# A residual mixture of experts and a GRU solved by turns: the reset gate kept over two of seven turns, x added by VectorE, and the first guess scanned in the next tile

### Which function is being tuned?

```python
def step(h, xs):                       # _L1_cond_ref, for each of 2048 positions
    xzt, xrt, xht = xs                 # x @ W_z, x @ W_r, x @ W
    z = jax.nn.sigmoid(xzt + h @ U_z + vz)
    r = jax.nn.sigmoid(xrt + h @ U_r + vr)
    hh = jnp.tanh(xht + r * h @ U + vh)
    h_new = (1.0 - z) * h + z * hh
    return (h_new, h_new)

x = x + _L0_cond_ref(x, cond, ...)     # shared expert + top-2 of 8 experts, / 3
x = x + _L1_cond_ref(cond, x, ...)     # the GRU above; x is (2, 2048, 512)
```

### Which lines change?

The reset gate is computed in turns 0, 2, 3, 4 and 5 only; turn 1 uses that of turn 0 and turn 6 that of turn 5, so that TensorE's total and seed, ScalarE's sigmoid and, in turn 6, one of VectorE's two operations (the step of r*h is now r times the step of h) fall away in these two. In them r*h is made right behind each stream's scan. x is added to the states by VectorE in the next chunk's turn 0, not by GpSimd; the change for the check is taken in turn 2, not 1. The squares of both streams are one operation, in turns 0, 4, 5 and 6. `left` holds the sum of both streams, with bounds B times as large. In `input_shares` the guess of tile i is scanned after block 3 of tile i+1, and stored after that tile's first share.

```diff
+RESETS = (0, 2, 3, 4, 5)
...
-BOUNDS = [KD * CH * x * x for x in [2e-3] * FINE + [1e-6]]
+BOUNDS = [B * KD * CH * x * x for x in [2e-3] * FINE + [1e-6]]
...
+                def store_guess(i):
+                    sp.wait_ge(guessed, i + 1)
+                    for q in range(PER_TILE):
+                        sp.dma_start(g.guess[i, q], guess[:, :, q * CH:(q + 1) * CH]).then_inc(guess_stored, 16)
...
-                    sp.wait_ge(guessed, i + 1)
-                    for q in range(PER_TILE):
-                        sp.dma_start(g.guess[i, q], guess[:, :, q * CH:(q + 1) * CH]).then_inc(guess_stored, 16)
+                        if c == 0 and i >= 1:
+                            store_guess(i - 1)
+                store_guess(TILES - 1)
...
+                def guess_states(i):
+                    dve.wait_ge(gates_done, 3 * (i + 1))
...
+                        if n == 3 and i >= 1:
+                            guess_states(i - 1)
...
+                guess_states(TILES - 1)
...
-        steps = sb("steps", [P, FINE, 2, KD, CH], F16)
+        steps = ctx.enter_context(nc.sbuf_tensor("steps", [P, FINE, B, 2, KD, CH], F16))
...
-                    total(0, R, r_sum)
-                    total(0, Z, z_sum)
-                    total(1, R, r_sum)
-                    if k < EXACT:
-                        seed(1, C, 0)
-                    if k == EXACT + 1:
-                        low(1, C, n)
-                        low(1, Z, n)
-                    if ahead:
-                        seed(0, R)
-                    total(0, C, c_sum)
-                    total(1, Z, z_sum)
-                    if ahead:
-                        seed(0, Z)
-                        seed(1, R)
-                    total(1, C, c_sum)
+                    if k in RESETS:
+                        total(0, R, r_sum)
+                        total(0, Z, z_sum)
+                        total(1, R, r_sum)
+                        if k < EXACT:
+                            seed(1, C, 0)
+                        if k == EXACT + 1:
+                            low(1, C, n)
+                            low(1, Z, n)
+                        if reset_next:
+                            seed(0, R)
+                        total(0, C, c_sum)
+                        total(1, Z, z_sum)
+                        if ahead:
+                            seed(0, Z)
+                        if reset_next:
+                            seed(1, R)
+                        total(1, C, c_sum)
+                    else:
+                        if reset_next:
+                            seed(0, R)
+                        total(0, Z, z_sum)
+                        if k < EXACT:
+                            seed(1, C, 0)
+                        total(0, C, c_sum)
+                        if reset_next:
+                            seed(1, R)
+                        total(1, Z, z_sum)
+                        if ahead:
+                            seed(0, Z)
+                        total(1, C, c_sum)
...
+                def square_change(count):
                     for b in streams:
                         act.wait_ge(change_done[b], count)
-                        nc.scalar.activation(square[b][:, FINE, 0], change[b][:], ACT.Square,
-                                             accum_out=g.left[:, FINE, b, bass.ds(count - 1, 1)]
-                                             ).then_inc(change_squared[b], 1)
+                    nc.scalar.activation(square[:, FINE, :, 0], change[:], ACT.Square,
+                                         accum_out=g.left[:, FINE, bass.ds(count - 1, 1)]).then_inc(change_squared, 1)
+
+                def square_steps(c, k):
+                    for b in streams:
+                        act.wait_ge(rh_step_done[b], c * FINE + k - EXACT)
+                    nc.scalar.activation(square[:, k - EXACT - 1], steps[:, k - EXACT - 1], ACT.Square,
+                                         accum_out=g.left[:, k - EXACT - 1, bass.ds(c, 1)]).then_inc(squared, 1)
...
+                    if k == 0 and followed:
+                        square_steps(c - 1, EXACT + 2)
                     if k == 1 and followed:
-                        end(c)
+                        keep_y(c)
+                    if k == EXACT + 1 and followed:
+                        square_steps(c - 1, EXACT + 3)
+                    if k == EXACT + 2 and followed:
+                        square_change(c)
+                    if k == TURNS - 1:
+                        square_steps(c, EXACT + 1)
...
+                def add_x(count):
+                    for b in streams:
+                        dve.wait_ge(x_add_loaded[b], 16 * count)
+                        dve.wait_ge(y_turn_done[b], count)
+                        nc.vector.tensor_tensor(y[b][:], x_add[b][:], after(state(b, TURNS - 1)), ALU.add
+                                                ).then_inc(y_done[b], 1)
...
+                    def reset_states(b, k):
+                        if k in RESETS:
+                            dve.wait_ge(r_done[b], resets(c, k))
                         if k == 0:
                             nc.vector.tensor_tensor(rh16[b][:], r16[b][:], guess[b][:], ALU.mult).then_inc(rh_done[b], 1)
                         elif k <= EXACT:
+                            dve.wait_ge(h_done[b], c * TURNS + k)
                             nc.vector.tensor_tensor(rh16[b][:], r16[b][:], before(h16[b]), ALU.mult
                                                     ).then_inc(rh_done[b], 1)
-                        else:
+                        elif k in RESETS:
                             nc.vector.tensor_tensor(product(b, k)[:], r[b][:], before(state(b, k - 1)), ALU.mult
                                                     ).then_inc(rh_made[b], 1)
-                            dve.wait_ge(rh_made[b], c * FINE + k - EXACT)
-                            if followed:
-
-                                dve.wait_ge(squared[b], c * FINE + k - EXACT - FINE)
+                            dve.wait_ge(rh_made[b], c * (FINE - 1) + k - EXACT)
                             nc.vector.tensor_tensor(rh_step(b, k), product(b, k)[:],
                                                     rh16[b][:] if k == EXACT + 1 else product(b, k - 1)[:],
                                                     ALU.subtract).then_inc(rh_step_done[b], 1)
-                    if k == 1 and followed:
+                        else:
+                            dve.wait_ge(h_step_done[b], c * FINE + k - EXACT)
+                            nc.vector.tensor_tensor(rh_step(b, k), r[b][:], h_step(b, k), ALU.mult
+                                                    ).then_inc(rh_step_done[b], 1)
+
+                    if k in RESETS:
+                        for b in streams:
+                            reset_states(b, k)
+                    if k == 0 and followed:
+                        add_x(c)
+                    if k == EXACT - 1 and followed:
                         changed(c)
...
+                        if k + 1 < TURNS and k + 1 not in RESETS:
+                            reset_states(b, k + 1)
 
                 all_chunks(dve, turn)
+                add_x(CHUNKS)
...
```

More of the change, by code:

```diff
@@ L1005, in split @@
                     ins.then_inc(x_split, 1)
+                def guess_states(i):
+                    dve.wait_ge(gates_done, 3 * (i + 1))
+                    nc.vector.tensor_tensor(timed(gain0), z0[:], timed(gain0), ALU.mult).then_inc(gain_done, 1)
+                    if i % (TILES // B) == 0:
+                        nc.vector.memset(gain0[:, :, 0:1], 0.0).then_inc(begun, 1)
+                    else:
+                        nc.vector.tensor_copy(gain0[:, :, 0:1], guess[:, :, TILE:TILE + 1]).then_inc(begun, 1)
+                    dve.wait_ge(gain_done, i + 1)
+                    dve.wait_ge(begun, i + 1)
+                    if i >= 1:
+                        dve.wait_ge(guess_stored, 16 * PER_TILE * i)
+                    flat = lambda t: t[:].rearrange("p k t -> p (k t)")
+                    nc.vector.tensor_tensor_scan(flat(guess), flat(keep0), flat(gain0), 0.0, ALU.mult, ALU.add
+                                                 ).then_inc(guessed, 1)
                 split_w(0)
@@ L1070, in gru @@
         h16, keep16, gain16 = [sb(n, long, F16) for n in ("h16", "keep16", "gain16")]
-        steps = sb("steps", [P, FINE, 2, KD, CH], F16)
+        steps = ctx.enter_context(nc.sbuf_tensor("steps", [P, FINE, B, 2, KD, CH], F16))
         h_fine, rh_fine = sb("h_fine", flat, F16), sb("rh_fine", flat, F16)
-        change, square = sb("change", flat), sb("square", [P, CHECKS, 2, KD, CH], F16)
+        change = ctx.enter_context(nc.sbuf_tensor("change", [P, B, KD, CH], F32))
+        square = ctx.enter_context(nc.sbuf_tensor("square", [P, CHECKS, B, 2, KD, CH], F16))
         y, y_rows = sb("y", flat), sb("y_rows", [P, D])
@@ L1087, in gru @@
         h_fine_done, rh_fine_done = sem("h_fine_done"), sem("rh_fine_done")
```

(114 more changed lines are left out.)

### Where does the old version spend its time?

How to read it: one execution, slowest core, us unless ns; L and a number is a source line. 1 busy time by engine, 2 the same in 40 slices (tenths; PEclk the granted TensorE clock), 3 DMA queues, 4 the chain that set the end, 5 groups by cost and what they waited for, 6 DMA issues and landing times. The chain is left out here.

```text
span 2273.4 us, 45335 instructions
## 1 busy us (share of the span) xinstructions
PE 2010.8 (88%) x18247; PEld 1699.2 (75%) x18247; DVE 1258.0 (55%) x2046; ACT 1000.8 (44%) x1836; POOL 229.0 (10%) x278
## 2 busy tenths in 40 slices
PE   7698999999988999569889968888888888888887
PEld 3377888888877888457667758888888888888886
DVE  2622332233345555345454437777777777777777
ACT  1210111011134555413233237777777777777776
POOL 0005710000001111222112000000000000000000
PEclk9799999999999999879999979999999999999999
DMA  9588720011134444455546421111111111111111
GB/s 324 195 364 315 281 92 16 39 55 55 55 93 156 151 153 154 152 191 185 204 146 206 148 93 39 52 49 47 47 51 51 51 51 51 51 51 51 51 51 60
DMA packets 126731, 262.85 MB, mean 116 GB/s; under 512 B 26421, under 2 KB 59445, under 8 KB 118090
## 3 DMA queue, kind: packets, MB, share of 16 engines
q1 hardware_dynamic: 108106, 201.14, 25.5%
q0 software_dynamic: 18560, 60.83, 7.5%
HBM read 144.49 MB, written 117.44 MB: 115 GB/s over the span
## 5 line engine op out<-in xcount | busy, mean ns | idle before, releaser
L1145 PE MATMUL gate_b<-steps_b,u_hi 128*128 128x128 f16 x4608 | 286.4, 220 | 59.9 <-DVE steps_b L1416 55.4
L1145 PEld LDWEIGHTS gate_b<-steps_b,u_hi 128*128 128x128 f16 x4608 | 258.4, 98 | 87.2 <-DVE steps_b L1416 69.2
L1355 DVE TENSOR_TENSOR_SCAN h_b<-keep_b,gain_b 128x520 f32<-128x520 f32 (+1 forms) x224 | 278.2, 1242 | 16.8 <-DVE gain_b L1393 2.9
L600 DVE TENSOR_TENSOR plain<-plain,factor_s 128x512 f32<-128x512 f32 x64 | 44.0, 688 | 376.3 <-PE factor_s L527 344.2
L564 ACT ACTIVATE plain<-up_s 128x512 f32<-128x512 f32 x64 | 38.3, 599 | 454.4 <-PE up_s L527 454.4
L1145 PE MATMUL gate_b<-h_b,u_hi 128*128 128x128 f16 x3072 | 195.9, 220 | 17.8 <-DVE h_b L1355 15.7
L1145 PEld LDWEIGHTS gate_b<-h_b,u_hi 128*128 128x128 f16 x3072 | 178.4, 97 | 29.9 <-DVE h_b L1355 26.9
L1278 ACT ACTIVATE cand_b<-gate_b 128x512 f32<-128x512 f32 (+1 forms) x224 | 134.2, 599 | 135.6 <-PE gate_b L1145 135.6
L1264 ACT ACTIVATE r_b<-gate_b 128x512 f16<-128x512 f32 (+1 forms) x224 | 133.8, 597 | 78.8 <-PE gate_b L1145 76.8
L903 PE MATMUL in_bank<-in_x_hi,w_hi 128*128 128x512 f32 x384 | 160.0, 417 | 3.2 <-DVE in_x_lo L1003 3.2
L904 PE MATMUL in_bank<-in_x_lo,w_hi 128*128 128x512 f32 x384 | 157.2, 409 | 0.0
(11 more groups left out here) (224 smaller groups left out, 4385.1 us busy)
## 6 DMA issues: line engine op xcount, KB each, us to landing
share_in_b<-input_shares SPq DMA_DIRECT2D x34, 768.0 KB, 5.3
input_shares<-in_shares SPq DMA_DIRECT2D x24, 1024.0 KB, 4.0
x_sorted<-nothing_s SPq DMA_DIRECT2D x1, 18432.0 KB, 48.0
rt_x_in<-x_sorted SPq DMA_DIRECT2D x72, 256.0 KB, 2.6
routed_rows<-rt_rows POOLq DMA_DIRECT2D x72, 256.0 KB, 2.4
plain<-x_t SPq DMA_DIRECT2D x17, 1024.0 KB, 6.7
x_rows<-in_x_dram SPq DMA_DIRECT2D x10, 1024.0 KB, 8.5
x_t<-x_cols SPq DMA_DIRECT2D x8, 1024.0 KB, 10.6
```

The source lines that it names most:

```text
L1145: ins = nc.tensor.matmul(to[:, m, :], weights[:, k, m * P:(m + 1) * P], columns[:, k, :], start=False, stop=m == KD - 1 and k == KD - 1, s ...
L1355: return nc.vector.tensor_tensor_scan(flat(to), flat(keep), flat(gain), 0.0, ALU.mult, ALU.add)
```

### How long did it take before?

| what | value |
|---|---|
| time, median of 3 runs (range) | 2276.7 us (2274.29 to 2277.91) |
| the profiled execution: own time / span | 2275.21 us / 2273.4 us |
| mean granted TensorE clock | 0.964 |
| busy: PE / DVE / ACT / POOL | 2010.8 / 1258.0 / 1000.8 / 229.0 us |
| one tile of the shares, from one guess scan to the next (1116.99 to 1158.64 us) | 41.7 us |
| first matmul of the shares to the first scan of the GRU | 980.9 to 1350.9 us |
| one chunk of the GRU (scan of turn 5, b0, at 1964.65 to 2022.06 us) | 57.4 us |
| of it, from scan of b0 to scan of b0, turns 5-6, 6-0, 0-1 | 8.42, 8.52, 7.54 us |
| turns 1-2, 2-3, 3-4, 4-5 | 7.75, 6.73, 9.94, 8.51 us |

### What happened to the run time?

The kernel now needs 5.2% less time.

The kernel took 2155.6 us (median of 4 runs, 2154.2 to 2158.2) against 2275.5 us before; the ratio is 0.9475, 95% interval 0.9459 to 0.9492: 120 us less. The forecast was 2172 us, in a range of 2152 to 2200. The profiled execution has a span of 2154.4 us, 119.0 less than before. (A share is a product of x1 with an input matrix; a mix is VectorE's weighted sum of the expert rows of a tile, which TensorE must turn before it can multiply the tile.)

What follows compares the result with a forecast made beforehand. The prediction took TensorE, idle before mixes, to bound the input shares and VectorE turn 6 of the GRU. 2276.7 less 27 (shares) and 80 (GRU) gave 2170 us; it stated 2172, 8 times in 10 between 2152 and 2200.

Steps and rivals of the forecast that it cites:

- Shares, the wait: Input shares: TensorE's 4.55 us idle before a mix goes in six of eight tiles, 6 x 4.5, about 27 us off.
- Shares, the sum: Input shares as a whole: about 27 us off, of which later copies may give back 1 or 2 us.
- Turn 6: GRU turn 6, bound by VectorE: two products (0.7 us each) and a 0.46 us wait go, 1.85 us a chunk.
- Turn 6 to turn 0: GRU: about 2 us of slowing beside GpSimd go, 1.4 us of additions come to VectorE; 1.0 us net a chunk.
- Turns 1 and 2: GRU: one total instead of three before turn 1's candidate, check subtraction moved to turn 2; 2.2 us a chunk through turn 2.
- The delay of 0.5 us: GRU turn 1: a doubled square on ScalarE may delay the first update gate by some 0.5 us.
- The sum: Whole kernel: 27 us off in the shares, 5.0 us a chunk or 80 us in the GRU, from 2276.7 to 2170 us.
- The rival: GRU: last change misses its bound, step-by-step pass runs, at least 8,000 us; slower by over 0.2% had chance 0.04.

### Why the time fell by 120 us, and where the forecast was short

The time went from 2275.5 to 2155.6 us. The main cause is the reset gate left out in two of seven turns: with it computed in all turns and the rest of the change in place the kernel took 2219.3 us, which is 62 us more by the ratios to the kernel before. The guess scanned in the next tile gave 37 us (alone: 2276.2 to 2238.8 us), and x on VectorE instead of GpSimd 20 us by the ratios (2177.7 us with GpSimd). The three add up to 119 us; each is uncertain by 3 to 5 us by the intervals of the ratios, so that the sum meets 120 so closely is in part luck. The traces say much the same of the reset gate: with it back, turn 6 was 1.75 us longer and turns 1 and 2 together 2.0 us, 60 us in 16 chunks.

**Shares, the wait: right in the sum.** The forecast was that TensorE's wait for the mix, 4.55 us in most tiles, goes in six of eight tiles, about 27 us. All of TensorE's waits for mixes together fell from 72.3 to 45.9 us, 26.4 us. But only five of the waits went; the sixth, in the tile where the u matrices are split ahead of the mix, was 11.15 us long and fell to 7.21. That this 3.9 us is near the 4.5 counted for it is luck.

**Shares, the sum: too small by 11 us, and this is the step that missed.** The forecast took the idle time of the wait as its whole price, and even allowed 1 or 2 us to be given back. But in the kernel before the granted clock was 1.00 up to the end of one such wait (at 1125.7 us), 0.50 in the 3.3 us behind it (0.63 over 4.6 us) and then 1.00 again: TensorE ran its first matmuls there at 1.2 instead of 2.4 GHz, 0.43 us apart instead of 0.23. The stage got 37.8 us shorter. That it was the clock was shown with the wait left in place and filled with matmuls whose sum nothing reads: the mix came no earlier, the DMA queues stayed full (share 0.99), the granted clock stayed at 1.00, tiles went from 41.6 and 42.8 us to 40.1, and the kernel took 2264.5 us instead of 2276.5. Of these 12 us, 10.0 are in the five tiles where the change removed the wait; the rest is mostly in the sixth, where the change keeps a wait of 7.21 us and a clock of 0.51 behind it. So the clock accounts for 10 of the 11 us, and about 1 stays open. A first version with the long filling in the wrong tile gave only 4.8 us: 28 matmuls too many made that tile 46.3 us instead of the 40.1 of the rightly filled ones, and the tile with the long wait was filled with 28 too few and kept 6.7 us of it.

The Trainium skill, TensorE: Matmul & The Clock Gate, Part 1, gives the two levels of the clock, 1.2 GHz when idle and 2.4 GHz when busy. The traces here agree: a granted clock of 0.50 and 0.43 us from matmul to matmul behind the wait, then 1.00 and 0.23 us.

**Turn 6: right in kind, 1.67 us a chunk for the 1.85 forecast.** VectorE bounds this turn, and two products of 0.7 us and a wait of 0.46 us went. In their place the step of r*h must wait for the step of h just ahead of it: the two start 0.72 us apart (1875.01 and 1875.73 us), not 0.61 as operations without such a wait do, 0.1 us in each stream.

**Turn 6 to turn 0: 1.18 us for the 1.0 forecast.** Before, two operations of VectorE took 0.9 and 1.0 us longer beside GpSimd's additions; both lengthenings went, and came back (1.57 and 1.17 us) with the addition on GpSimd. VectorE's own two additions (1.29 us together) stand where it had waited 1.25 us for the first candidate before.

The Trainium skill, GPSIMD Engine Reference, section Specifications, says that GpSimd shares its SBUF interfaces with VectorE and contends with those instructions of it that have two SBUF inputs or run in a two-port mode. The trace agrees for the multiplication with two inputs, 1.61 instead of 0.69 us; in which mode the copy runs, which has one input, no run here shows.

**Turns 1 and 2: right, 2.22 us a chunk for 2.2.** Turn 0 to 1 gave 2.75 us and turn 1 to 2 took 0.53 back: turn 2 has the subtraction for the check now. With the reset gate back in turn 1 the two took 2.0 us more, so that some 0.2 us is all that the moved subtraction and the moved squares gave. The delay of 0.5 us that the forecast feared from the doubled square on ScalarE (1.90 us) did not reach VectorE: behind it ScalarE still waited 0.20 us for TensorE before the first candidate. In turn 1 the trace now has no wait of VectorE ahead of the scan of stream b0; but the candidate is done at 1891.95 us and VectorE takes it at 1891.98, so the two arrive together, and a faster VectorE alone would gain little there.

**The sum.** 5.16 us a chunk instead of 5.0 makes 82.2 us in the GRU for 80, and the shares 37.8 for 27. That is 13 of the 16 us between 2172 and 2155.6; 2 more were added when the sum of 2170 us was rounded up, and 1 lies in the time of before, 2276.7 us then and 2275.5 beside the run of after. The rival, a step-by-step pass of some 8,000 us because the last change misses its bound, did not come: with these inputs the turns settle without a new reset gate in turns 1 and 6. The traces say nothing of other inputs.

### What carries over to other kernels?

A wait of the engine that bounds a stage can cost more than its length when that engine is TensorE, here 1.55 to 2.7 us beside 4.55: count also the slow matmuls behind it, read from the granted clock in a window right behind the wait. If such a wait can't be removed, filling it with matmuls whose result is dropped gave back that second part here, but too many of them cost their full time (28 too many, 6.2 us in one tile). An operation moved off a busy engine can slow that engine from its new place: compare the duration of the same instruction with and without GpSimd at work beside it before you call GpSimd free.

### What did the runs show of the hardware?

- A wait of 4.55 us brought TensorE's clock to half for the matmuls behind it; the price read from tile lengths was 1.55 us in some tiles (41.64 against 40.09 us) and 2.7 us in others (42.79 against 40.09 us) with the same wait. The trace shows where the difference lies: matmuls stood 0.43 us apart until 5.6 us behind the wait in one of the longer tiles (1041.31 to 1046.91 us), and until 3.1 us in one of the shorter (1125.70 to 1128.75). Why the clock stayed low longer was not tried. The wait of 11.15 us cost no more than the short ones (47.96 us filled down to 46.65).
- GpSimd's addition of 128x512 float32 (1.18 us) beside VectorE lengthened a multiplication of that size by 0.9 us, and a copy of only four columns from 0.17 to 1.17 us. For the copy that is nearly all of GpSimd's operation; other sizes were not tried.
- A DMA share of 0.99 did not slow TensorE: 0.39 to 0.40 us for a matmul of 512 columns at full clock, as elsewhere; and behind the wait of 11.15 us the clock was 0.50 with a DMA share of 0.00.
